# One rolling buffer for loading and splitting the expert weights in a fused decoder layer

## The chip, the cores and the metric

One core of one Trainium2 chip runs the whole program. The metric is the device time of one execution in microseconds. Three runs of the kernel before gave 254.49, 253.25 and 251.37 us, so the median is 253.25 us.

## What is computed

A decoder layer with post-normalisation on a batch of 8 sequences of 112 rows of 256 numbers (`x`), with 375 context rows for each sequence. Three residual steps follow each other, each with a layer norm:

```
x = layernorm(x + self_attention(x))            # causal, linear position bias, W_qk and W_v
x = layernorm(x + cross_attention(x, ctx))      # Wq, Wk, Wv, Wo
top = argmax(x @ gate_w.T + gate_b + expert_bias)          # one expert of 8 for each row
x = layernorm(x + relu(x @ w1[top] + b1[top]) @ w2[top] + b2[top])
```

The weights `w1` (8 x 256 x 1024) and `w2` (8 x 1024 x 256) are fp32, 2 MB for each expert and 16.8 MB in all. The kernel multiplies by them with products of 16-bit halves: each fp32 weight is kept as a high half (fp16, the rounded value) and a low half (bf16, what is left of it).

## The kernel before, in words

The program is one hand-ordered stream for each engine, with semaphores between them. It has three stages.

- **First stage** (about 6 to 50 us): self-attention, `first_attention(n)` on TensorE for n = 0 to 8. Pass n projects sequence n and finishes sequence n - 1. The small products that prepare the folded attention weights lie in between (`prepare`).
- **Second stage** (about 50 to 142 us): cross-attention, `second_attention(n)` for n = 0 to 8. In pass n TensorE does, in this order: transposes of the probabilities of n - 1 (`pcT`), the gate product of n - 3, the query projection of n (`rT`), probabilities times context of n - 1 (`ccT`), scores of n (`sc2`), the output product of n - 1 (`out2`), and then the transposes of `x2` (n - 2), `x1` and the context (n + 1). VectorE makes `y2` from `out2` (line 702) and normalises it (lines 616, 623, GpSimd's 323 and 325, then 628).
- **Third stage** (from about 148 us): routing of rows to experts, and then the expert products in tiles of 128 rows, 11 of them in this run (`slot`), bound by TensorE.

The expert weights are prepared beside the first two stages. They are cut into 32 quarters (4 for each expert, 128 x 1024 fp32, 512 KB). SyncE loads a quarter into `stage`, which has room for four (line 271 for `w1`, 275 for `w2`). ScalarE copies it to `w_hi` as fp16 in two pieces of 512 columns (`split_hi`, called through the helper at line 435). VectorE subtracts that from the staged value and writes `w_lo` in two pieces (`split_lo`, line 642). How many pieces each engine does in a pass stands in four lists:

```
LOW_FIRST = [0, 0, 2, 2, 2, 3, 3, 3, 3]
LOW_SECOND = [4] * B + [6, 2]
HIGH_FIRST = [0, 2, 2, 2, 3, 3, 3, 3, 4]
HIGH_SECOND = [4] * B + [6]
```

Since a slot of `stage` serves every fourth quarter, the load of quarter i waits for both halves of quarter i - 4 (`load_quarter`). In pass n of the second stage ScalarE does one piece between the `rT` and `ccT` copies, two after the `ccT` copy, then the exponentials (line 538) and the copies of `x1T`, `cT` and `x2T`, and then one more piece. VectorE does its four pieces at the end of the pass, after `ln_apply` (line 628) has written `x2`. SyncE's queue also carries the context loads (line 261) and the stores of `x2` (line 279), all in one fixed order. Before the first expert product TensorE waits until all quarters are split.

Of the kernel before, what the change touches and what calls it, by code (L numbers as in the profile page):

```python
# [23 lines left out]
F32 = mybir.dt.float32  # L24
# [14 lines left out]
def decoder_layer(nc, x, ctx_in, w_qk, w_v, slope, wk, w_xv, bv, wq, bq, wo, bo,  # L39
# [21 lines left out]
    with ExitStack() as stack:  # L61
# [11 lines left out]
        w_hi = sb("w_hi", [P, E * WE], F16)  # L73
        w_lo = sb("w_lo", [P, E * WE], BF16)
# [20 lines left out]
        stage = sb("stage", [P, WE])  # L95
        spare = [w[:, (E - 1) * WE:E * WE].bitcast(F32).rearrange("p (n c d) -> p n c d", n=4, c=DC) for w in (w_hi, w_lo)]
        raw_wv, raw_wo, raw_wq, raw_wk = (spare[0][:, n] for n in range(4))
        raw_xv = spare[1][:, 0]
# [93 lines left out]
        def cols2(b, n=S):  # L192
# [9 lines left out]
            stage_in0 stage_in1 stage_in2 stage_in3 hi_ready0 hi_ready1 hi_ready2 hi_ready3  # L202
            lo_ready0 lo_ready1 lo_ready2 lo_ready3
# [3 lines left out]
            pcT_psum pcT_ready ccT_psum ccT_ready out2_psum y2_ready y2_bn y2_agg y2_eps y2_rstd x2_ready x2_stored  # L207
# [6 lines left out]
        s = {n: sem(n) for n in names}  # L214
        c_in = [s[f"ctx_in{u}"] for u in range(CW)]
# [12 lines left out]
        def piece_at(i):  # L228

            return i // 8, i // 2 % 4, i % 2  # L230

        def part(w, e, q, h):

            at = e * WE + q * QW + h * HALF
            return w[:, at:at + HALF]

        def staged(q, h):
            return stage[:, q * QW + h * HALF:q * QW + (h + 1) * HALF]
# [3 lines left out]
        HIGH_FIRST = [0, 2, 2, 2, 3, 3, 3, 3, 4]  # L242
        HIGH_SECOND = [4] * B + [6]
# [6 lines left out]
        @block.sync  # L250
        def _(sp):
            def load(name, dst, src):
                sp.dma_start(dst, src, allow_slow_non_contiguous=True).then_inc(s[name], 16)

            def load_weight(name, dst, src):
                load(name, dst, src.rearrange("(c p) e -> p c e", p=P))

            def load_ctx(b):
                if b >= CW:
                    sp.wait_ge(s["ccT_psum"], b - CW + 1)  # L260
                sp.dma_start(cw[b % CW].rearrange("p c d -> p (c d)"),
                             ctx_in[b].rearrange("(p c) d -> p (c d)", c=KC)).then_inc(c_in[b % CW], 16)

            def load_quarter(i):

                e, q = i // 4, i % 4
                if e:
                    sp.wait_ge(s[f"hi_ready{q}"], 2 * e)
                    sp.wait_ge(s[f"lo_ready{q}"], 2 * e)
                if q < 2:  # L270
                    sp.dma_start(stage[:, q * QW:(q + 1) * QW], w1[e, q * P:(q + 1) * P, :]).then_inc(s[f"stage_in{q}"], 16)
                else:
                    h = q - 2
                    src = w2[e, h * F // 2:(h + 1) * F // 2, :].rearrange("(c p) d -> p c d", p=P)
                    sp.dma_start(stage[:, q * QW:(q + 1) * QW].rearrange("p (c d) -> p c d", d=D), src).then_inc(s[f"stage_in{q}"], 16)

            def store_x2(b):
                sp.wait_ge(s["x2_ready"], b + 1)
                sp.dma_start(x2_rows[b * S:(b + 1) * S, :], x2[b % 2][:, :]).then_inc(s["x2_stored"], 16)

            load("x0_in", x_all[:, 0, :], x[0])
            load("x_in0", x_all[:, 1:4, :], x[1:4].rearrange("b s d -> s b d"))
            load_weight("a_in", raw_wq, wq)
            load_weight("a_in", raw_wk, wk)
            load_quarter(0)
            load("x_in1", x_all[:, 4:B, :], x[4:B].rearrange("b s d -> s b d"))
            load_weight("m_in", raw_wo, wo)
            load_weight("m_in", raw_xv, w_xv)
            for i in range(1, 4):
                load_quarter(i)  # L290
            for b in range(CW):
                load_ctx(b)

            done = 0
            loaded = 4
            for n in range(B + 1):
                done += LOW_FIRST[n]
                while loaded < min(4 + done // 2, 4 * E):
                    load_quarter(loaded)
                    loaded += 1  # L300
            for n in range(B + 2):
# [4 lines left out]
                done += LOW_SECOND[n]  # L306
                while loaded < min(4 + done // 2, 4 * E):
                    load_quarter(loaded)
                    loaded += 1
# [3 lines left out]
        def _(pool):  # L313
# [96 lines left out]
            pool.wait_ge(s["x2_stored"], 16 * B)  # L410
# [22 lines left out]
        def _(act):  # L433
# [3 lines left out]
            pieces = iter(range(PIECES))  # L437

            def split_hi(count):

                for _ in range(count):
                    i = next(pieces, None)
                    if i is None:
                        return
                    e, q, h = piece_at(i)
                    act.wait_ge(s[f"stage_in{q}"], 16 * (e + 1))
                    copy(part(w_hi, e, q, h), staged(q, h)).then_inc(s[f"hi_ready{q}"], 1)
# [73 lines left out]
            for n in range(B + 1):  # L521
# [9 lines left out]
                split_hi(HIGH_SECOND[n] // 4)  # L531
# [12 lines left out]
                split_hi(HIGH_SECOND[n] - HIGH_SECOND[n] // 4 - HIGH_SECOND[n] // 2)  # L544
            copy_x2T(B - 1)
            split_hi(PIECES)
# [32 lines left out]
        def _(dve):  # L579
# [53 lines left out]
            def split_lo(count):  # L633

                for _ in range(count):
# [3 lines left out]
                    e, q, h = piece_at(i)  # L639
                    dve.wait_ge(s[f"hi_ready{q}"], 2 * e + h + 1)  # L640
                    dve.wait_ge(s[f"stage_in{q}"], 16 * (e + 1))
                    dve.tensor_tensor(part(w_lo, e, q, h), staged(q, h), part(w_hi, e, q, h), ALU.subtract).then_inc(s[f"lo_ready{q}"], 1)  # L642
# [46 lines left out]
            for n in range(B + 1):  # L689
# [18 lines left out]
                if n >= 1:  # L708
                    if n >= 3:
                        dve.wait_ge(s["x2_stored"], 16 * (n - 2))  # L710
# [172 lines left out]
        def _(pe):  # L883
# [220 lines left out]
            for q in range(4):  # L1104
                pe.wait_ge(s[f"hi_ready{q}"], 2 * E)
                pe.wait_ge(s[f"lo_ready{q}"], 2 * E)
# [3 lines left out]
            def first_product(e, u, h):  # L1110

                for d in range(DC):
                    at = bass.ds(e * WE + d * F + h * FH, FH)
                    pe.matmul(bank[h][:, :], xgT_hi[u][:, d, :], w_hi[:, at], start=(d == 0), stop=False)  # L1114
                    pe.matmul(bank[h][:, :], xgT_lo[u][:, d, :], w_hi[:, at], start=False, stop=False)  # L1115
                    last = pe.matmul(bank[h][:, :], xgT_hi[u][:, d, :], w_lo[:, at], start=False, stop=(d == DC - 1))  # L1116
# [9 lines left out]
            def second_product(e, u, n, chunks):  # L1126

                for c in chunks:
# [85 lines left out]
```

## Time and profile before

| | us |
|---|---|
| median of three runs | 253.25 |
| the profiled execution, its own time | 251.6 |
| its span | 249.8 |
| TensorE busy (matmul) | 190.2 |
| VectorE busy | 136.9 |
| ScalarE busy | 115.8 |
| GpSimd busy | 70.2 |

Busy time of TensorE includes stretches at half its clock: the mean granted clock over the span is 0.847 of full speed. The profile's own time lies inside the range of the three runs, 1.65 us under their median. To read it, look for the waits that end last in each stage; the totals alone do not tell which of the engines holds up the others.

### The profile page before, as it was taken

What the parts mean: (1) busy time and instruction counts of PE and PEld (TensorE: products, weight loads), DVE (VectorE), ACT (ScalarE), POOL (GpSimd) and SP (SyncE); (2) the same over time, 40 slices, a digit from 0 to 9 for tenths busy, and PEclk for the clock granted to TensorE, in tenths of its full rate; (3) what the DMA queues carried; (4) which work ended last, traced back from release to release, by engine and by line L of the source; (5) the groups of instructions that cost most, each with busy time, mean ns of one, the idle gap of its engine ahead of it and who ended that gap; (6) DMA issues with size and microseconds to landing.
All of it is one profiled execution on the core that took longest, in us unless ns stands there. A gap on an engine that the chain in (4) does not pass through costs nothing.

```text
span 249.8 us, 4380 instructions
## 1 busy us (share of the span) xinstructions
PE 190.2 (76%) x1168; PEld 147.0 (59%) x1169; DVE 136.9 (55%) x397; ACT 115.8 (46%) x316; POOL 70.2 (28%) x125
## 2 busy tenths in 40 slices
PE   7998996856948985679745514698999999999910
PEld 7787785736727873467544314446776666766700
DVE  0249566774354473563738528504677777767640
ACT  2476565646606356265362250035555666655500
POOL 3731333240102021120210100421155454555441
PEclk9999799785895799997985555569999999999985
DMA  5994526455251625434235070100011111101100
GB/s 158 331 282 149 181 85 197 127 161 166 90 180 70 196 80 222 146 123 168 87 101 189 25 247 1 42 21 22 1 45 27 42 31 35 33 23 37 29 25 12
DMA packets 17006, 26.14 MB, mean 105 GB/s; under 512 B 1738, under 2 KB 13284, under 8 KB 16992
## 3 DMA queue, kind: packets, MB, share of 16 engines
q1 hardware_dynamic: 14848, 22.74, 28.5%
q0 software_dynamic: 1472, 2.71, 4.0%
q10 hardware_dynamic: 672, 0.52, 0.7%
q8 instruction: 7, 0.11, 0.2%
q14 instruction: 7, 0.06, 0.1%
HBM read 24.12 MB, written 2.37 MB: 106 GB/s over the span
## 4 chain that ended last, share of the span: by engine, by line
PE 44%; DVE 15%; DMA 14%; issue 6%; ACT 6%; POOL 3%; DVEq 1%; POOLq 0%; SPq 0%; ACTq 0%
PE bank L885 14%; DMA stage<-in_L_ffn_w 14%; DVE w_lo L642 6%; PE bank L1114 5%; PE bank L1115 4%; PE bank L1116 4%; PE bank L1135 3%; PE bank L1123 3%; PE bank L1134 3%; PE bank L1136 3%; ACT w_hi L435 3%; POOL st L325 2%; DVE st L616 2%; DVE y L702 1%; ACT work L435 1%
## 5 line engine op out<-in xcount | busy, mean ns | idle before, releaser
L435 ACT ACTIVATE w_hi<-stage 128x512 f16<-128x512 f32 x64 | 38.0, 623 | 46.3 <-DMA stage<-in_L_ffn_w 46.0
L435 ACT ACTIVATE work<-bank 128x224 f32<-128x224 f32 (+3 forms) x66 | 30.0, 456 | 35.2 <-PE bank L1116 15.6
L642 DVE TENSOR_TENSOR w_lo<-stage,w_hi 128x512 bf16<-128x512 f32 x64 | 41.9, 709 | 1.1 <-ACT w_hi L435 1.0
L323 POOL TENSOR_TENSOR st<-st 112x1 f32<-112x1 f32 (+1 forms) x27 | 7.1, 262 | 116.4 <-DVE st L623 116.4
L570 ACT ACTIVATE work<-bank,b1T 128x128 f32<-128x128 f32 x88 | 26.4, 373 | 17.9 <-PE bank L1123 17.9
L832 DVE CAST work<-work 128x256 f16<-128x256 f32 x44 | 13.5, 307 | 22.2 <-ACT work L570 22.2
L387 POOL DMA_INDIRECT work<-x_rows,idx_in x13 | 15.1, 1164 | 34.1 <-DVE idx_in L811 14.7
L1134 PE MATMUL bank<-w_hi,work 128*128 x88 | 24.0, 273 | 0.2 <-DVE work L834 0.2
L1135 PE MATMUL bank<-w_hi,work 128*128 x88 | 24.0, 273 | 0.0
L1136 PE MATMUL bank<-w_lo,work 128*128 x88 | 24.0, 273 | 0.0
L885 PE MATMUL bank<-m_x,ccT 128*112 128x256 f32 x32 | 10.6, 462 | 16.0 <-ACT ccT L435 16.0
L885 PE MATMUL bank<-work 128*112 128x112 f32 (+2 forms) x72 | 17.3, 365 | 7.1 <-ACT work L530 3.6
L834 DVE TENSOR_TENSOR work<-work 128x256 bf16<-128x256 f32 x44 | 18.8, 428 | 1.5
L1114 PE MATMUL bank<-w_hi,work 128*128 x44 | 17.8, 404 | 2.2 <-DVE work L827 2.2
L885 PEld LDWEIGHTS bank<-m_x,ccT 128*112 128x112 f32 x32 | 6.0, 206 | 20.9 <-ACT ccT L435 19.6
L325 POOL TENSOR_TENSOR st<-st 112x1 f32<-112x1 f32 (+1 forms) x27 | 17.4, 645 | 2.1
L1115 PE MATMUL bank<-w_hi,work 128*128 x44 | 17.7, 402 | 0.0
L1116 PE MATMUL bank<-w_lo,work 128*128 x44 | 17.5, 397 | 0.0
L885 PE MATMUL bank<-pcT,work 125*128 125x112 f32 x96 | 16.8, 343 | 0.2 <-ACT pcT L435 0.2
L885 PEld LDWEIGHTS bank<-pcT,work 125*128 125x128 f32 x96 | 15.9, 256 | 0.5 <-ACT pcT L435 0.4
L406 POOL DMA_INDIRECT out<-work,idx_out x11 | 11.2, 1019 | 16.2 <-DVE work L628 16.2
L885 PEld LDWEIGHTS bank<-work 128*112 128x112 f32 (+1 forms) x72 | 9.6, 177 | 10.0 <-ACT work L530 3.8
(170 smaller groups left out, 359.7 us busy)
## 6 DMA issues: line engine op xcount, KB each, us to landing
stage<-in_L_ffn_w SPq DMA_DIRECT2D x32, 512.0 KB, 4.1
work<-in_ctx SPq DMA_DIRECT2D x8, 375.0 KB
x_rows<-x SPq DMA_DIRECT2D x8, 112.0 KB, 1.9
work<-in_x SPq DMA_DIRECT2D x1, 448.0 KB, 9.0
work<-in_x SPq DMA_DIRECT2D x1, 336.0 KB, 5.1
wqk_s<-in_L_attn_W_qk ACTq DMA_DIRECT2D x1, 256.0 KB, 3.9
w_hi<-in_L_xattn_Wq SPq DMA_DIRECT2D x1, 256.0 KB, 5.6
w_hi<-in_L_attn_W_v ACTq DMA_DIRECT2D x1, 256.0 KB, 6.3
```

The lines of the kernel that those rows point to most:

```text
L325: pool.tensor_tensor(var, var, st[0:rows, 41:42], ALU.pow).then_inc(s[f"y{n}_rstd"], 1)
L435: return act.activation(dst, src, ACT.Copy, scale=scale)
L570: last = act.activation(hid[:, c * P:(c + 1) * P], bank[2 + h][:, k * P:(k + 1) * P], ACT.Relu, bias=b1T[:, bass.ds(e * FC + c, 1)])
L642: dve.tensor_tensor(part(w_lo, e, q, h), staged(q, h), part(w_hi, e, q, h), ALU.subtract).then_inc(s[f"lo_ready{q}"], 1)
L834: dve.tensor_tensor(hid_lo[u][:, at], hid[:, at], hid_hi[u][:, at], ALU.subtract).then_inc(s[f"lo{q}_ready"], 1)
L885: return pe.matmul(dst, lhsT, rhs, start=(k == 0), stop=(k == last))
L1114: pe.matmul(bank[h][:, :], xgT_hi[u][:, d, :], w_hi[:, at], start=(d == 0), stop=False)
L1115: pe.matmul(bank[h][:, :], xgT_lo[u][:, d, :], w_hi[:, at], start=False, stop=False)
L1116: last = pe.matmul(bank[h][:, :], xgT_hi[u][:, d, :], w_lo[:, at], start=False, stop=(d == DC - 1))
L1134: pe.matmul(bank[4 + u][:, 0:D], hi, w_hi[:, at], start=(c == 0), stop=False)
L1135: pe.matmul(bank[4 + u][:, 0:D], lo, w_hi[:, at], start=False, stop=False)
L1136: pe.matmul(bank[4 + u][:, 0:D], hi, w_lo[:, at], start=False, stop=False)
```

## The change

`stage`, `w_hi` and `w_lo` become one tensor `w_all` of 36 slots, each of the size of one fp32 quarter (4 KB in each partition; the total size is the same 144 KB). Quarter i is loaded into slot i + 4. Its halves go to slot i: the high half to the first 2 KB, the low half to the last 2 KB. Slot i held the fp32 data of quarter i - 4, so the high half of i may be written once the first low piece of i - 4 is done, and the low half once its second one is.

- SyncE's loads no longer wait for the halves. Load i waits only until load i - 16 has landed; load 29 also waits for `m_psum`, since the last three slots first hold small weights. Quarters 1 to 15 are issued before the first stage's work needs them, quarters 16 and 17 at once behind them, and from then on two in each round of SyncE's second loop.
- ScalarE rounds a whole quarter (1024 columns) with one instruction, 32 instructions in place of 64. It now waits for `lo_ready`, as well as for the load.
- VectorE's pieces are as before, with one more wait, on its own `lo_ready`.
- `x2_stored` is two semaphores, one for each buffer. The expert products read their halves from `w_all` at other addresses.

```diff
-        w_hi = sb("w_hi", [P, E * WE], F16)
-        w_lo = sb("w_lo", [P, E * WE], BF16)
+        AHEAD = 4
+        w_all = sb("w_all", [P, (4 * E + AHEAD) * QW])
+        w_f16 = w_all[:, :].bitcast(F16)
+        w_bf16 = w_all[:, :].bitcast(BF16)
...
-        stage = sb("stage", [P, WE])
...
+        IN_FLIGHT = 16
+        quarter_sems = [sem(f"quarter_in{i}") for i in range(IN_FLIGHT)]
+        def wait_quarter(e, i):
+            e.wait_ge(quarter_sems[i % IN_FLIGHT], 16 * (i // IN_FLIGHT + 1))
...
+        def high(e, q, at, n):
+            return w_f16[:, bass.ds(e * 2 * WE + q * 2 * QW + at, n)]
+        def low(e, q, at, n):
+            return w_bf16[:, bass.ds(e * 2 * WE + q * 2 * QW + QW + at, n)]
+        def raw(i, at, n):
+            return w_all[:, (i + AHEAD) * QW + at:(i + AHEAD) * QW + at + n]
...
-        HIGH_FIRST = [0, 2, 2, 2, 3, 3, 3, 3, 4]
-        HIGH_SECOND = [4] * B + [6]
+        HIGH_FIRST = [0, 1, 1, 1, 2, 1, 2, 2, 2]
+        HIGH_SECOND = [2] * B + [4]
...
-                if e:
-                    sp.wait_ge(s[f"hi_ready{q}"], 2 * e)
-                    sp.wait_ge(s[f"lo_ready{q}"], 2 * e)
+                if i >= IN_FLIGHT:
+                    wait_quarter(sp, i - IN_FLIGHT)
+                if i == 4 * E - 3:
+                    sp.wait_ge(s["m_psum"], 1)
...
-            for i in range(1, 4):
+            for i in range(1, 8):
                 load_quarter(i)
             for b in range(CW):
                 load_ctx(b)
...
+            for i in range(8, 16):
+                load_quarter(i)
             for n in range(B + 1):
-                done += LOW_FIRST[n]
-                while loaded < min(4 + done // 2, 4 * E):
...
+                if n < B:
+                    load_quarter(16 + 2 * n)
+                    load_quarter(17 + 2 * n)
                 if 1 <= n and n + CW - 1 < B:
                     load_ctx(n + CW - 1)
-                if 1 <= n <= B:
+                if n >= 1:
                     store_x2(n - 1)
...
-                    act.wait_ge(s[f"stage_in{q}"], 16 * (e + 1))
-                    copy(part(w_hi, e, q, h), staged(q, h)).then_inc(s[f"hi_ready{q}"], 1)
+                    if i >= AHEAD:
+                        act.wait_ge(s["lo_ready"], 2 * (i - AHEAD) + 1)
+                    wait_quarter(act, i)
+                    copy(high(i // 4, i % 4, 0, QW), raw(i, 0, QW)).then_inc(s["hi_ready"], 1)
...
-                split_hi(HIGH_SECOND[n] // 4)
...
-                split_hi(HIGH_SECOND[n] - HIGH_SECOND[n] // 4 - HIGH_SECOND[n] // 2)
+                split_hi(HIGH_SECOND[n] - HIGH_SECOND[n] // 2)
...
+                    dve.wait_ge(s["hi_ready"], i + 1)
+                    wait_quarter(dve, i)
+                    if i >= AHEAD:
+                        dve.wait_ge(s["lo_ready"], 2 * (i - AHEAD) + 2)
+                    dve.tensor_tensor(low(i // 4, i % 4, h * HALF, HALF), raw(i, h * HALF, HALF),
+                                      high(i // 4, i % 4, h * HALF, HALF), ALU.subtract).then_inc(s["lo_ready"], 1)
```

The order of instructions moves on two engines. First ScalarE, from the end of one pass of the second stage to the end of the next; `w_hi<-stage` is a high half before, `w_all<-w_all` is one now. Before:

```order
L435 ACTIVATE w_hi<-stage 128x512 [waits stage_in2]
L435 ACTIVATE pcT<-bank 125x336 [waits pcT_psum]
L530 ACTIVATE work<-bank,c_x 128x112 [waits rT_psum]
L530 ACTIVATE work<-bank,c_x 128x112
L435 ACTIVATE w_hi<-stage 128x512 [waits stage_in3]
L435 ACTIVATE ccT<-bank 128x224 [waits ccT_psum]
L435 ACTIVATE w_hi<-stage 128x512 [waits stage_in3]
L435 ACTIVATE w_hi<-stage 128x512 [waits stage_in0]
L538 ACTIVATE pc,st<-bank,st 112x375 [waits sc2_max]
```

The same stretch now, with the line numbers of the changed kernel:

```order
L436 ACTIVATE w_all<-w_all 128x1024 [waits quarter_in1,lo_ready]
L436 ACTIVATE pcT<-bank 125x336 [waits pcT_psum]
L532 ACTIVATE work<-bank,c_x 128x112 [waits rT_psum]
L532 ACTIVATE work<-bank,c_x 128x112
L436 ACTIVATE ccT<-bank 128x224 [waits ccT_psum]
L436 ACTIVATE w_all<-w_all 128x1024 [waits quarter_in2,lo_ready]
L539 ACTIVATE pc,st<-bank,st 112x375 [waits sc2_max]
```

The piece between `rT` and `ccT` is gone, and the piece ahead of the `pcT` copy has become a whole quarter that also waits for VectorE's `lo_ready`. Second SyncE's queue, which issues the loads, around the first `x2` stores. Before:

```order
L275 DMA stage<-in_L_ffn_w 128x4x256 [waits lo_ready2,hi_ready2]
L261 DMA work<-in_ctx 125x768 [waits ccT_psum]
L279 DMA x_rows<-x_0 112x256 [waits x2_ready]
L275 DMA stage<-in_L_ffn_w 128x4x256 [waits lo_ready3,hi_ready3]
L271 DMA stage<-in_L_ffn_w 128x1024 [waits lo_ready0,hi_ready0]
L261 DMA work<-in_ctx 125x768 [waits ccT_psum]
L279 DMA x_rows<-x_1 112x256 [waits x2_ready]
```

Now (the first two rows are quarters 18 and 19, the two behind the store are 20 and 21):

```order
L282 DMA w_all<-in_L_ffn_w 128x4x256 [waits quarter_in2]
L282 DMA w_all<-in_L_ffn_w 128x4x256 [waits quarter_in3]
L267 DMA work<-in_ctx 125x768 [waits ccT_psum]
L286 DMA x_rows<-x_0 112x256 [waits x2_ready]
L278 DMA w_all<-in_L_ffn_w 128x1024 [waits quarter_in4]
L278 DMA w_all<-in_L_ffn_w 128x1024 [waits quarter_in5]
L267 DMA work<-in_ctx 125x768 [waits ccT_psum]
L286 DMA x_rows<-x_1 112x256 [waits x2_ready]
```

No load waits for the halves of an earlier quarter any more; it waits for the landing of the load 16 places ahead of it. On TensorE and VectorE the order of instructions is unchanged.

## Rows read from the trace of the kernel before

**Rows 1.** Chain that ended last, shares of the span by line (the page).

```profile
PE bank L885 14%; DMA stage<-in_L_ffn_w 14%; DVE w_lo L642 6%; PE bank L1114 5%; PE bank L1115 4%; PE bank L1116 4%; PE bank L1135 3%; PE bank L1123 3%; PE bank L1134 3%; PE bank L1136 3%; ACT w_hi L435 3%; POOL st L325 2%; DVE st L616 2%; DVE y L702 1%; ACT work L435 1%
```

**Rows 2.** Costliest groups: operation, shapes, xcount | busy, mean ns | idle before.

```profile
L435 ACT ACTIVATE w_hi<-stage 128x512 f16<-128x512 f32 x64 | 38.0, 623 | 46.3 <-DMA stage<-in_L_ffn_w 46.0
L642 DVE TENSOR_TENSOR w_lo<-stage,w_hi 128x512 bf16<-128x512 f32 x64 | 41.9, 709 | 1.1 <-ACT w_hi L435 1.0
```

**Rows 3.** Chain that ended last, one pass of stage two: start us, us, what.

```profile
100.78 1.29 DVE w_lo L642 x2
...
102.13 3.46 DMA stage<-in_L_ffn_w
...
107.70 0.50 DVE y L702
```

**Rows 4.** Timeline of that pass: start us, us, engine, line [idle before <-releaser].

```profile
101.02 1.50 PE L885 MATMUL bank<-pcT,work 125*128 125x112 f32 x12
...
102.36 1.43 PE L885 MATMUL bank<-work 128*112 128x375 f32 x4
...
106.55 1.12 PE L885 MATMUL bank<-m_x,ccT 128*112 128x256 f32 x4 [2.76 <-ACT ccT L435]
...
110.02 0.70 DVE L628 TENSOR_SCALAR x<-y,st 112x256 f32<-112x256 f32 x1 [0.60 <-POOL st L325]
110.28 0.37 ACT L435 ACTIVATE x2T<-bank 128x224 f32<-128x224 f32 x1
...
110.65 2.48 DVE L642 TENSOR_TENSOR w_lo<-stage,w_hi 128x512 bf16<-128x512 f32 x4
...
111.04 0.47 ACT L435 ACTIVATE pcT<-bank 125x336 f32<-125x336 f32 x1
```

**Rows 5.** Timeline: end of stage one and start of two, ScalarE and VectorE.

```profile
40.85 0.63 ACT L435 ACTIVATE w_hi<-stage 128x512 f16<-128x512 f32 x1 [1.39 <-DMA stage<-in_L_ffn_w]
...
50.06 3.63 DVE L642 TENSOR_TENSOR w_lo<-stage,w_hi 128x512 bf16<-128x512 f32 x3
...
51.19 1.15 ACT L435 ACTIVATE w_hi<-stage 128x512 f16<-128x512 f32 x2 [2.56 <-DMA stage<-in_L_ffn_w]
...
57.86 0.56 ACT L538 ACTIVATE pc<-bank,st 112x375 f32<-112x375 f32 x1
```

**Rows 6.** Timeline: first and last of the eight `y2`, and the tail.

```profile
66.22 0.48 DVE L702 SCALAR_TENSOR_TENSOR y<-bank,st,x1b 112x256 f32<-112x256 f32 x1 [0.32 <-PE bank L885]
...
139.03 0.48 DVE L702 SCALAR_TENSOR_TENSOR y<-bank,st,x1b 112x256 f32<-112x256 f32 x1 [0.90 <-PE bank L885]
...
141.81 0.63 PE L974 MATMUL bank<-ident,x 112*128 112x112 f32 x2 [1.09 <-DVE x L628]
...
147.53 0.92 PE L885 MATMUL bank<-gwT,x2T 128*112 128x8 f32 x4 [5.08 <-ACT x2T L435]
...
148.48 0.22 DVE L740 TENSOR_TENSOR logit<-bank,gb 112x64 f32<-112x64 f32 x1 [5.52 <-PE bank L885]
```

**Rows 7.** By windows: PE, PEld, DVE, ACT, POOL busy, clock, DMA share, GB/s.

```profile
97.83:107.70 9.87, 6.61 (x48) 5.34 (x47) 5.26 (x11) 4.38 (x12) 1.43 (x3) 1.00 0.43 139
45.00:48.00 3.00, 2.93 (x14) 2.45 (x13) 2.81 (x8) 2.18 (x6) 1.47 (x2) 0.65 0.03 12
75.00:84.00 9.00, 8.17 (x34) 7.36 (x35) 4.60 (x10) 4.70 (x13) 1.43 (x3) 0.50 0.27 92
...
12.00:15.00 3.00, 2.89 (x21) 2.52 (x20) 0.68 (x3) 2.15 (x6) 1.75 (x3) 1.00 1.08 338
```

**Rows 8.** Timeline of TensorE where the granted clock is low.

```profile
25.43 0.70 PE L885 MATMUL bank<-pT,work 112*128 112x112 f32 x4 [0.52 <-ACT pT L435]
...
26.58 2.03 PE L885 MATMUL bank<-wvT,work 128*112 128x256 f32 x4
...
33.07 1.12 PE L885 MATMUL bank<-wvT,work 128*112 128x256 f32 x4
...
61.03 2.77 PE L885 MATMUL bank<-pcT,work 125*128 125x112 f32 x12
```

More of the change, by code:

```diff
@@ L93, in decoder_layer @@
         gb = sb("gb", [S, E])
[L95 to L98 removed]
+        spare = w_all[:, (4 * E + AHEAD - 3) * QW:].rearrange("p (n c d) -> p n c d", n=6, c=DC)
+        raw_wv, raw_wo, raw_wq, raw_wk, raw_xv = (spare[:, n] for n in range(5))
         woT = raw_wq
@@ L408, in rows_out @@
                                         y3n[u], None, bounds_check=last_row, oob_is_err=False).then_inc(scattered[u], 16)
-            pool.wait_ge(s["x2_stored"], 16 * B)
+            for u in range(2):
+                pool.wait_ge(s[f"x2_stored{u}"], 16 * B // 2)
             gather(0, 0)
@@ L435, in copy @@
                 return act.activation(dst, src, ACT.Copy, scale=scale)
-            pieces = iter(range(PIECES))
+            quarters = iter(range(4 * E))
             def split_hi(count):
                 for _ in range(count):
-                    i = next(pieces, None)
+                    i = next(quarters, None)
                     if i is None:
                         return
-                    e, q, h = piece_at(i)
-                    act.wait_ge(s[f"stage_in{q}"], 16 * (e + 1))
-                    copy(part(w_hi, e, q, h), staged(q, h)).then_inc(s[f"hi_ready{q}"], 1)
+                    if i >= AHEAD:
+                        act.wait_ge(s["lo_ready"], 2 * (i - AHEAD) + 1)
+                    wait_quarter(act, i)
+                    copy(high(i // 4, i % 4, 0, QW), raw(i, 0, QW)).then_inc(s["hi_ready"], 1)
             def load(name, dst, src):
@@ L638, in split_lo @@
                         return
[L639 to L642, printed above, removed]
+                    i, h = i // 2, i % 2
+                    dve.wait_ge(s["hi_ready"], i + 1)
[4 more added lines that the diff above has]
+                                      high(i // 4, i % 4, h * HALF, HALF), ALU.subtract).then_inc(s["lo_ready"], 1)
             def prepare(n):
@@ L1103, in _ @@
             pe.wait_ge(s["b2_in"], 16)
-            for q in range(4):
-                pe.wait_ge(s[f"hi_ready{q}"], 2 * E)
-                pe.wait_ge(s[f"lo_ready{q}"], 2 * E)
+            pe.wait_ge(s["hi_ready"], 4 * E)
+            pe.wait_ge(s["lo_ready"], PIECES)
             used = pe.value_load(slots_used[0:1, 0:1], min_val=TILES, max_val=SLOTS)
@@ L1112, in first_product @@
                 for d in range(DC):
[L1113 to L1116, printed above, removed]
+                    pe.matmul(bank[h][:, :], xgT_hi[u][:, d, :], high(e, d, h * FH, FH), start=(d == 0), stop=False)
+                    pe.matmul(bank[h][:, :], xgT_lo[u][:, d, :], high(e, d, h * FH, FH), start=False, stop=False)
+                    last = pe.matmul(bank[h][:, :], xgT_hi[u][:, d, :], low(e, d, h * FH, FH), start=False, stop=(d == DC - 1))
                 last.then_inc(s[f"pre{h}_psum"], 1)
```

39 lines of the change are left out of this document (11 added, 28 removed).

## The prediction

> **What bounds the kernel now.** I read the chain of waits first. By line [rows 1] it gives 14% of the span to the transfer of expert weights into `stage`, about 34 us, as much as to all fp32 products of the attention. The groups [rows 2] say who sits in that time: ScalarE is idle for 46.0 us ahead of its high halves, released by the load. The chain through one pass of the second stage [rows 3] shows the loop. VectorE finishes two low pieces (1.29 us), which frees a slot. The load takes 3.46 us; then come ScalarE's high piece (0.62 [rows 2]), its copy of `ccT`, TensorE's `out2`, which had idled 2.76 us for that copy (1.12 [rows 4]), and VectorE starts `y2` at 107.70, whose layer norm leads to the next low pieces. One quarter of load latency lies on the path in every pass, although the DMA engines are less than half busy (0.43 over this pass, 139 GB/s, where 338 GB/s are reached between 12 and 15 us [rows 7]). The eight `y2` start from 66.22 to 139.03 us [rows 6], so seven passes take 72.81 us, 10.4 us each. No engine is full in a pass: TensorE works 6.61 us of 9.87 at full clock, VectorE 5.26, ScalarE 4.38 [rows 7]. The third stage waits for no load: TensorE's expert products carry its chain [rows 1].
>
> **What goes, and what stands in its place.** The load's wait for freed slots goes. Is the data then there in time? At 338 GB/s [rows 7] a 512 KB quarter takes 1.6 us. Ahead of quarter 8 lie about 8 MB (inputs, small weights, eight quarters, three context blocks), so it lands near 28 us and quarter 11 near 33; ScalarE wants them after 42 us. Quarters 20 and up are issued two in each pass, at least five ahead of ScalarE, some 20 us or more, against a landing in a few us. I count no wait on loads.
>
> But a new wait appears. ScalarE has rounded 12 quarters when the second stage begins, and in pass n it rounds quarters 12 + 2n (behind the `ccT` copy) and 13 + 2n (at the pass's end). The second one writes into slot 13 + 2n, which holds the fp32 data of quarter 9 + 2n, so it waits for `lo_ready` at 19 + 4n. VectorE has done 18 + 4n pieces before its own four in pass n. So each pass ends with ScalarE waiting for the first low piece of the same pass, and VectorE does that piece only after `ln_apply`. Behind ScalarE's quarter are queued the `pcT` copy and, behind that, `ccT` on TensorE. The other quarter of the pass needs 17 + 4n, long done. In the first stage the lists give ScalarE's needs (at most 15 pieces) one pass or more ahead.
>
> **The new loop, from rows.** From the start of `y2` (107.70) to `ln_apply` (110.02) 2.32 us; to the first low piece (110.65) 0.63; that piece about 0.68, since four take 2.48; the signal 0.05 [rows 3, 4]. Then the whole-quarter copy, which the trace before doesn't show. Lower bound: one 512-column copy, 0.62; upper bound: two of them, 1.24 [rows 2]. A second copy back to back adds 0.52 (two in 1.15, [rows 5]), and a fixed part is saved, so I take 1.05, with 0.95 until the `pcT` copy may start. That copy 0.49. Then `ccT` until `sc2` may start 1.34 (101.02 to 102.36), `sc2` 1.43, less about 0.17 by which the next product starts early, 1.26, and `out2` up to `y2` 1.15 [rows 3, 4]. Sum: 2.32 + 0.63 + 0.68 + 0.05 + 0.95 + 0.49 + 1.34 + 1.26 + 1.15 = 8.87; with a little for VectorE's extra wait, 9.0 us for each of six passes. In the seventh VectorE has its four low pieces and then six more (`LOW_SECOND[8]`) ahead of the last `y2`: 2.95 + 10 x 0.62 + 0.1 = 9.3 us. Together 63.3 against 72.81: 9.5 us saved.
>
> **Up to the first `y2`.** ScalarE's wait of 1.39 us ahead of 40.85 us goes [rows 5]. It does two quarters there (2.0) in place of three pieces and the wait (two pieces 1.15, the wait, and 0.63: 3.1): 1.1 saved. In the other passes of the first stage TensorE doesn't wait for ScalarE's pieces, and two quarters in place of three pieces cost 0.4 us under cover of the projection; with that cover gone it would be 0.8 in all. At the stage's end four pieces and a wait of 2.56 become 2.0 us, and VectorE's three low pieces, spread over 3.63 us, fit into 1.9 [rows 5]. The clock is 0.65 between 45 and 48 us [rows 7], behind the hole at 40 us; without it about 0.6 is saved. Walking the order through, `y1` of the last sequence comes at 46.7, its low pieces and `ln_apply` end at 50.65, the maximum is ready at 51.15, and the first exponential of stage two starts at 51.2 where it stood at 57.86 [rows 5]: 6.7 saved. From there with rows at full clock: exponential and two copies to 52.5, quarter 13 to 53.5, `pcT` copy to 53.9, `ccT` to 55.4, `sc2` to 56.9, `out2` to 58.0. The first `y2` starts at 58.0 in place of 66.22: 8.2 us.
>
> **The tail.** From the last `y2` to the logits it takes 9.45 us now [rows 6], because ScalarE waits for one more load ahead of the last `x2T` copy. Now all quarters have landed, and its last two quarters need `lo_ready` 55, done before `y2`. What remains is 2.78 until the transposes (141.81), 0.63 for them, 0.37 for the copy [rows 4], 0.92 for the gate: 4.7. Saved: 4.75. Routing, the last six low pieces behind it and the expert products keep their instructions and operand sizes; I count them at nothing. Its TensorE lines hold 25% of the chain, some 62 us [rows 1]; if the new addresses cost them anything, each per cent would be 0.6 us, either way.
>
> **Sum.** 8.2 + 9.5 + 4.75 = 22.45 us off the profiled 251.6, thus 229.15. That is at full clock.
>
> **The clock.** It takes the granted clock of the rows. Before, low stretches were half hidden behind the load wait; now `ccT`, `sc2` and `out2` of each pass all lie on the path. At 1.2 GHz `ccT` took 2.77 us (61.03) against 1.50 [rows 4, 8], and all three would add about 3.6 to a pass. After 75 us the clock was at 0.50 for 9 us and TensorE busy for 8.17 of them; in the pass from 97.83 it stayed at 1.00 with 6.61 of 9.87 busy [rows 7]. So I can't say which passes will fall. I allow two falls of about 3.6 us, costing 1.8 each: 3.6. The largest hole in TensorE's loop shrinks from 2.76 us [rows 4] to about 1.9 (ahead of `ccT`), and TensorE is busy for 6.61 of 9.0 us.
>
> By the Trainium skill (TensorE: Matmul & The Clock Gate, Part 1: the HAM clock gate) the low clock is the default and sustained activity releases it; only idling brings it back. By that rule the shorter hole would keep the clock up through the stage, and nothing would be allowed. The rows disagree in one place: at 26.58 us four products take 2.03 us, where the same ones take 1.12 at 33.07, after a wait of only 0.52 us [rows 8]. So I keep the allowance, and list the rule's outcome as a rival.
>
> Forecast: 229.15 + 3.6 = 232.75 for an execution like the profiled one, 18.85 less than it. Off the median of 253.25 that is 234.4.
>
> **Rivals.**
> - *The clock never falls in stage two.* For it: 97.83 to 107.70 us ran at full clock with longer holes. Against: it was low at 61 and at 75 to 84 us [rows 7, 8]. 253.25 - 22.45 = 230.8. Chance 0.18. This is the outcome that the skill's rule gives.
> - *ScalarE isn't held by `lo_ready`.* Then the loop is closed by TensorE and the copies ahead of the gate: 7.45 us from gate to gate (6.61 us of TensorE [rows 7], and some 0.8 in which it waits for the exponential and the `x2T` copy), and six passes save 9.3 more, 225.1. The counts above speak against it. Chance 0.08.
> - *Several more falls, or the whole-quarter copy near its upper bound and more on the path than I see*, 240 to 248 us: each fall 1.8, the copy 0.2 a pass. Chance 0.08.
> - *The loads still hold it up.* If SyncE's queue or the landing order brings the quarters late, ScalarE waits 3 to 4 us a pass as now, and only the tail and part of the first stage are won: 248 to 254. Against: the lead of 20 us. Chance 0.07.
> - *Slower.* TensorE stays at half clock through the second stage. Then each of eight passes costs 3.6 more: 28.8 - 22.45 = 6.35 lost, 259.6. It decides from six of eight passes on (22.45 / 3.6 = 6.2). For it: the pass from 75 us was low throughout [rows 7]. Against: the denser work. Chance 0.05.
>
> **Numbers.** The forecast itself has 0.54, its own range 231 to 240 us. Range for 8 in 10: 226 to 246 us (forecast, clock rival, most of the third, some of the second). About 2% is what a measurement of this kernel can tell from no change, 5 us here: faster 0.54 + 0.18 + 0.08 + 0.08 = 0.88, same 0.07, slower 0.05.
>
> **What the changed profile should show.** No idle time of ScalarE on loads (46.0 before), at most 1 or 2 us. ScalarE idle some 1.3 us ahead of one whole-quarter copy in each pass, released by VectorE's low piece. The copy at 1.05 us. `y2` from 58 to 121 us, 9.0 us apart, longer where the clock is low. Logits 4.7 us behind the last `y2`. Third stage as long as before, 101.3 us from the logits (148.48 [rows 6]) to the end of the span. DMA near its full rate until about 45 us. I would be wrong if the loop closed without the low piece (then 7.5 us apart), if a load still released ScalarE, or if the clock rather than the waits set the pass.

## The result, and the profile after

| | before | after |
|---|---|---|
| median of the runs, us | 253.53 (251.37 to 254.49) | 241.78 (241.02 to 245.77) |
| profiled execution, us | 251.6 | 241.77 (span 240.0) |
| first `y2` starts at | 66.22 | 60.25 |
| eighth `y2` starts at | 139.03 | 134.56 |
| logits at | 148.48 | 139.38 |

The changed kernel takes 0.954 of the time before (95% interval 0.946 to 0.962), four runs each: 11.7 us less, where 18.85 were forecast. Where the runs of a kernel lie on two levels a few us apart, as in several experiments below, a median is over all of them, and a ratio is over the lower level and given only where several runs lie on it. 241.78 lies in the range (226 to 246), but not for the reason of the main forecast: it is the case of several more falls of the clock, which had a chance of 0.08.

Between the two profiled executions 9.8 us went: 5.97 ahead of the first `y2`, 4.63 in the tail (9.45 to 4.82) and 0.7 in the third stage, while the seven passes became longer, 72.81 to 74.31. The waits on loads are all gone, and the loop that they held up has not become shorter.

Costliest groups of the changed kernel, in the form of [rows 2]: line, engine, operation, out<-in, count, then busy and mean ns, and the idle time ahead.

```profile
L645 DVE TENSOR_TENSOR w_all<-w_all 128x512 bf16<-128x512 f32 x64 | 41.7, 709 | 0.0
L436 ACT ACTIVATE w_all<-w_all 128x1024 f16<-128x1024 f32 x32 | 33.0, 1048 | 16.1 <-DVE w_all L645 16.1
...
L889 PE MATMUL bank<-pcT,work 125*128 125x112 f32 x96 | 21.0, 402 | 15.4 <-ACT pcT L436 15.4
```

ScalarE's 46.0 us of waiting for loads [rows 2] have become 16.1, all of them for VectorE's low piece. The whole-quarter copy takes 1048 ns. The third row is `ccT`: TensorE idles 15.4 us ahead of it, for the `pcT` copy that is queued behind ScalarE's wait.

One pass of the changed kernel in the timeline, as in [rows 4] (start, us, engine and line, idle time ahead and its releaser):

```profile
92.93 0.48 DVE L706 SCALAR_TENSOR_TENSOR y<-bank,st,x1b 112x256 f32<-112x256 f32 x1 [0.32 <-PE bank L889]
...
95.87 2.48 DVE L645 TENSOR_TENSOR w_all<-w_all 128x512 bf16<-128x512 f32 x4
...
96.59 1.06 ACT L436 ACTIVATE w_all<-w_all 128x1024 f16<-128x1024 f32 x1 [1.90 <-DVE w_all L645]
97.55 0.43 ACT L436 ACTIVATE pcT<-bank 125x336 f32<-125x336 f32 x1
...
98.03 2.66 PE L889 MATMUL bank<-pcT,work 125*128 125x112 f32 x12 [1.76 <-ACT pcT L436]
...
100.49 2.05 PE L889 MATMUL bank<-work 128*112 128x375 f32 x4
...
102.38 1.02 PE L889 MATMUL bank<-m_x,ccT 128*112 128x256 f32 x4
...
103.45 0.48 DVE L706 SCALAR_TENSOR_TENSOR y<-bank,st,x1b 112x256 f32<-112x256 f32 x1 [0.32 <-PE bank L889]
```

Read it in two halves. From `y2` to the start of `ccT` it takes 5.10 us, and the forecast's terms for this stretch add up to 2.32 + 0.63 + 0.68 + 0.05 + 0.95 + 0.49 = 5.12. From `ccT` to the next `y2` it takes 5.42 us where the rows at full clock gave 1.34 + 1.26 + 1.15 = 3.75. All of the difference lies in `ccT` (2.66 in place of 1.50) and `sc2` (2.05 in place of 1.43): the granted clock is 1.00 through the hole of 1.76 us, falls 0.3 us into `ccT`, and is 0.50 from 98.33 to 101.70. By windows (duration, busy times of PE, PEld, DVE, ACT and POOL, granted clock, DMA share, GB/s), for the first pass, two in the middle, the last and the tail:

```profile
60.25:71.86 11.61, 8.50 (x42) 6.79 (x41) 5.36 (x11) 4.76 (x11) 1.44 (x3) 0.71 0.47 149
71.86:82.40 10.54, 8.27 (x48) 6.53 (x47) 5.37 (x11) 4.75 (x12) 1.43 (x3) 0.84 0.46 143
...
92.93:103.45 10.52, 8.26 (x48) 6.80 (x47) 5.26 (x12) 4.93 (x12) 1.43 (x3) 0.84 0.47 145
124.31:134.56 10.25, 6.04 (x27) 4.96 (x25) 7.59 (x16) 4.28 (x8) 0.74 (x2) 0.73 0.04 12
134.56:139.38 4.82, 2.79 (x12) 1.93 (x10) 2.71 (x7) 2.60 (x4) 0.74 (x2) 0.50 0.09 27
```

No pass ran at 1.00, as the pass of [rows 7] did; five in the middle take 10.37 to 10.54 us each at about 0.84, a part of the pass at 1.2 GHz and the rest at 2.4. The clock fell in each of the seven.

The hand-over from stage one to stage two, by the changed kernel's timeline, is the third place:

```profile
48.47 1.09 POOL L325 TENSOR_TENSOR st<-st 112x1 f32<-112x1 f32 x1
48.47 3.64 DVE L645 TENSOR_TENSOR w_all<-w_all 128x512 bf16<-128x512 f32 x3
...
49.78 1.06 ACT L436 ACTIVATE w_all<-w_all 128x1024 f16<-128x1024 f32 x1 [1.48 <-DVE w_all L645]
...
50.12 1.43 POOL L334 TENSOR_TENSOR x1b<-work,b_x 112x256 f32<-112x256 f32 x2
...
52.92 0.57 ACT L539 ACTIVATE pc<-bank,st 112x375 f32<-112x375 f32 x1 [2.08 <-DVE st L699]
```

VectorE's three low pieces still take 3.64 us, as in [rows 5], though no load can hold them now. The forecast had them fit into 1.9. GpSimd works beside them; experiment five asks whether that is the reason.

### The profile page after: what moved, and what is told of

Same layout as the page of the kernel before. It is cut to its first block, busy times and chain, and to the rows that moved or that the text cites. A ratio compares the mean times of both kernels' runs of the same rounds, so it can differ in the third digit from the quotient of the medians.

```text
span 240.0 us, 4338 instructions
## 1 busy us (share of the span) xinstructions
PE 188.8 (79%) x1158; PEld 147.0 (61%) x1169; DVE 137.0 (57%) x397; ACT 112.9 (47%) x284; POOL 70.3 (29%) x125
## 4 chain that ended last, share of the span: by engine, by line
PE 49%; DVE 14%; SPq 9%; DMA 8%; issue 7%; ACT 6%; POOL 4%; DVEq 1%; POOLq 0%; ACTq 0%
PE bank L889 20%; DMA w_all<-in_L_ffn_w 8%; PE bank L1116 6%; DVE w_all L645 4%; PE bank L1117 4%; ACT w_all L436 4%; PE bank L1125 3%; PE bank L1138 3%; PE bank L1136 3%; PE bank L1137 3%; PE bank L1118 3%; SPq L267 3%; SPq L278 3%; POOL st L325 2%; DVE st L617 2%
## 5 line engine op out<-in xcount | busy, mean ns | idle before, releaser
L436 ACT ACTIVATE work<-bank 128x224 f32<-128x224 f32 (+3 forms) x66 | 30.0, 456 | 38.2 <-PE bank L901 16.1
L645 DVE TENSOR_TENSOR w_all<-w_all 128x512 bf16<-128x512 f32 x64 | 41.7, 709 | 0.0
L436 ACT ACTIVATE w_all<-w_all 128x1024 f16<-128x1024 f32 x32 | 33.0, 1048 | 16.1 <-DVE w_all L645 16.1
L889 PE MATMUL bank<-pcT,work 125*128 125x112 f32 x96 | 21.0, 402 | 15.4 <-ACT pcT L436 15.4
L889 PEld LDWEIGHTS bank<-pcT,work 125*128 125x128 f32 x96 | 19.2, 302 | 16.6 <-ACT pcT L436 16.6
L889 PE MATMUL bank<-work 128*112 128x112 f32 (+2 forms) x72 | 20.9, 422 | 4.6 <-DVE work L796 3.5
L1136 PE MATMUL bank<-w_all,work 128*128 x88 | 24.0, 273 | 0.3 <-DVE work L838 0.2
L1138 PE MATMUL bank<-w_all,work 128*128 x88 | 24.0, 273 | 0.0
L1137 PE MATMUL bank<-w_all,work 128*128 x88 | 24.0, 273 | 0.0
L699 DVE TENSOR_REDUCE st<-bank 112x1 f32<-112x375 f32 x8 | 4.4, 547 | 29.2 <-PE bank L889 29.2
L1116 PE MATMUL bank<-w_all,work 128*128 x44 | 17.4, 396 | 2.9 <-DVE work L831 2.2
L1117 PE MATMUL bank<-w_all,work 128*128 x44 | 17.3, 393 | 0.0
L889 PEld LDWEIGHTS bank<-work 128*112 128x112 f32 (+1 forms) x72 | 11.4, 205 | 8.7 <-DVE work L796 3.6
L1118 PE MATMUL bank<-w_all,work 128*128 x34 | 13.4, 394 | 0.0
L1125 PE MATMUL bank<-ident,work 128*128 128x128 f32 x88 | 13.3, 273 | 0.0
```

Source lines behind the costliest of these rows:

```text
L436: return act.activation(dst, src, ACT.Copy, scale=scale)
L645: dve.tensor_tensor(low(i // 4, i % 4, h * HALF, HALF), raw(i, h * HALF, HALF), high(i // 4, i % 4, h * HALF, HALF), ALU.subtract).then_in ...
L889: return pe.matmul(dst, lhsT, rhs, start=(k == 0), stop=(k == last))
L1116: pe.matmul(bank[h][:, :], xgT_hi[u][:, d, :], high(e, d, h * FH, FH), start=(d == 0), stop=False)
L1117: pe.matmul(bank[h][:, :], xgT_lo[u][:, d, :], high(e, d, h * FH, FH), start=False, stop=False)
L1118: last = pe.matmul(bank[h][:, :], xgT_hi[u][:, d, :], low(e, d, h * FH, FH), start=False, stop=(d == DC - 1))
```

## The experiments

Three questions are open. Is it the wait for the low piece that keeps the loop from shrinking? If so, through its length, or through the clock behind the hole? And what stretches the low pieces? The first four runs shared a chip and its runs of the kernel before (median 254.35), the last four another (253.12).

**One: a fifth slot ahead.** With `AHEAD = 5` each quarter's halves go into a slot whose fp32 data was read a quarter earlier. Room for it comes from small buffers that are free by then. The result computed is the same.

```diff
-        AHEAD = 4
+        AHEAD = 5
...
-        b2_raw = sb("b2_raw", [E, D])
...
-        bv_wide = sb("bv_wide", [P, DC, S])
-        bo_row = sb("bo_row", [1, D])
...
+        bv_wide = x2T
...
+        b2_raw = pc[0:E, 0:D]
+        bo_row = pcT.rearrange("p c n -> p (c n)")[0:1, 0:D]
```

> One slot more (37), so that ScalarE's second quarter of a pass needs lo_ready 17 + 4n, which VectorE reached a pass earlier; three small tensors share space with others to make room, nothing else differs. Theory A (the wait for the pass's first low piece closes the loop, and the hole that it makes in TensorE ahead of ccT lets the clock fall): ScalarE no longer idles for a low piece (16.1 us in the changed kernel), a pass takes 7.5 us in place of 10.5, ccT takes 1.5 us in place of 2.4 to 2.7, total 222 to 227 us. Theory B (the clock falls once in each pass whatever ScalarE waits for, and TensorE's 8.3 us of work at that clock set the pass): the idle goes but a pass takes about 8.8 us, total about 232 us.

Measured: 218.60 us (217.62 to 218.74), 0.860 of before (0.855 to 0.865), less than the 222 to 227 expected, since a pass takes 6.85 us and not 7.5. Two of its costliest groups:

```profile
L436 ACT ACTIVATE w_all<-w_all 128x1024 f16<-128x1024 f32 x32 | 33.1, 1050 | 0.0
...
L889 PE MATMUL bank<-pcT,work 125*128 125x112 f32 x96 | 13.5, 295 | 1.3 <-ACT pcT L436 1.3
```

Its windows, for a pass in the middle and the last one:

```profile
82.66:89.51 6.85, 6.35 (x48) 5.42 (x47) 5.26 (x12) 4.93 (x12) 1.43 (x3) 1.00 0.64 212
103.22:111.94 8.72, 4.50 (x31) 3.59 (x29) 7.50 (x16) 6.40 (x11) 0.74 (x2) 1.00 0.22 73
```

ScalarE's 16.1 us are gone, TensorE works 6.35 of 6.85 us at full clock, and the loop is now TensorE's own. The wait is what held it: 10.52 - 6.85 = 3.7 us a pass. This run alone doesn't say how much of that is the wait and how much the clock. The last pass is bound by VectorE's ten low pieces.

**Two: one quarter less in stage one.** The same lag of five, with 36 slots: ScalarE rounds one quarter less in the first stage and one more in the last group, so that each later one needs a low piece that is long done.

```diff
-        HIGH_FIRST = [0, 1, 1, 1, 2, 1, 2, 2, 2]
-        HIGH_SECOND = [2] * B + [4]
+        HIGH_FIRST = [0, 1, 1, 1, 2, 1, 2, 2, 1]
+        HIGH_SECOND = [2] * B + [5]
```

> The same wait removed by the schedule: the changed kernel with ScalarE one quarter less ahead (HIGH_FIRST ends with 1, HIGH_SECOND with 5), 36 slots as before. Theory A: passes of 7.5 us, but the last one gains less since VectorE's low pieces there now need a quarter rounded in the same pass; 223 to 229 us. Theory B: about 233 us. If the buffer space itself mattered and not the wait, this would stay at 242 us while the run with 37 slots falls.

Measured: 215.39 to 221.22 us, median 219.21. In the profiled execution (221.22) ScalarE's idle time ahead of its 32 copies is 0.1 us. Its passes in the middle take 6.85 to 7.24 us, for instance:

```profile
76.32:83.18 6.86, 6.36 (x48) 5.42 (x47) 5.26 (x11) 4.94 (x12) 1.43 (x3) 1.00 0.76 250
```

The slot itself isn't needed: two numbers in the lists do the same work as 4 KB more on each partition.

**Three: fill the hole, keep the wait.** TensorE transposes a constant eight times into a bank that is free, ahead of its wait for `pcT`. The dummy products add work and change no result; ScalarE's wait stays.

```diff
+    FILL = 8
...
                 if k >= 0:
+                    warm_up(FILL)
                     pe.wait_ge(s["pcT_ready"], k + 1)
```

> The wait stays; TensorE does eight idle transposes of 128x128 into the bank of ccT (1.8 us at full clock) in the hole of 1.76 us ahead of ccT in every pass. Theory A: the clock stays at full speed, ccT takes 1.5 and sc2 1.4 us, a pass takes 8.9 to 9.1 us in place of 10.5, total 231 to 234 us, which is what was forecast for the changed kernel at full clock. If the fall has another cause, the pass stays at 10.5 us or grows, 242 us or more.

Measured: 232.19 us over all four runs (228.35 to 235.75); the two of the lower level, 228.35 and 230.55, are 0.904 of before (0.895 to 0.913). The eight products took 1.04 us, where 1.8 was expected. The profile is that of the execution of 228.35. The group of the whole-quarter copies:

```profile
L437 ACT ACTIVATE w_all<-w_all 128x1024 f16<-128x1024 f32 x32 | 33.0, 1049 | 16.1 <-DVE w_all L646 16.1
```

TensorE in the timeline of a pass, from the dummy products on:

```profile
78.87 1.04 PE L1079 MATMUL bank<-ident 128*128 128x128 f32 x8
80.80 1.59 PE L890 MATMUL bank<-pcT,work 125*128 125x112 f32 x12 [0.89 <-ACT pcT L437]
82.22 1.43 PE L890 MATMUL bank<-work 128*112 128x375 f32 x4
83.49 1.02 PE L890 MATMUL bank<-m_x,ccT 128*112 128x256 f32 x4
```

The windows of that pass and of the last:

```profile
75.69:84.55 8.86, 7.47 (x56) 6.30 (x55) 5.26 (x11) 4.93 (x12) 1.43 (x3) 1.00 0.54 177
...
111.14:121.13 9.99, 6.70 (x35) 5.47 (x33) 7.58 (x16) 4.28 (x8) 0.74 (x2) 0.76 0.04 12
```

ScalarE waits as long as in the changed kernel, to the tenth of a us, and yet all passes but the last take 8.86 to 8.87 us: the forecast's sum of rows at full clock was 8.87. So of the 3.7 us between 10.52 and 6.85, 1.65 are the clock and 2.0 the wait. In the last pass a hole of 2.56 us was left behind the dummy products, and `ccT` took 2.64 us again. The runs of 233.83 and 235.75 us had a mean granted clock of 0.91 and 0.92, this one 0.93; that the filled hole kept the clock in them too isn't shown.

The hole's length alone isn't the rule: [rows 7] had a pass at 1.00 with a hole of 2.76 us ahead of `out2` [rows 4], and in the changed kernel each hole of 1.76 us ahead of `ccT` was followed by the low clock. Nor do the instructions alone decide it. In stage one, which this edit doesn't touch, the changed kernel's mean granted clock is 0.66 between 26 and 31 us, where four products that start at 26.34 take 1.78 us; here the same four, behind the same waits of about 0.75 and 0.42 us, start at 26.46 and take 1.12, and the clock stays at 1.00. The prediction had set such a fall in the kernel before beside a wait of 0.52 us [rows 8]. Without it stage one's last `y` comes at 45.31, not 46.83, so 1.5 us of this execution's lead aren't the edit's.

**Four: the wait behind work that doesn't need it.** The second quarter moves behind the `rT` copies of the next pass, where its low piece is nearly done.

```diff
                 if n >= 1:
+                    split_hi(1)
                     act.wait_ge(s["ccT_psum"], n)
...
-                split_hi(HIGH_SECOND[n] - HIGH_SECOND[n] // 2)
+                if n == B:
+                    split_hi(2)
```

> The changed kernel with the pass's second quarter moved behind the rT copies of the next pass, so that the pcT copy is not queued behind the wait for the low piece; the wait itself stays, now ahead of the ccT copy. Theory A (what is queued behind the wait matters, not the wait alone): ccT starts when rT is done, the low piece is there by then, a pass takes 7.5 to 8.0 us, total 223 to 229 us. If any wait of ScalarE for the low piece closes the loop, a pass stays above 9 us and the total above 232 us.

Measured: 213.56 to 220.62 us, median 219.89, three of the four runs at 219 or more. In the profiled execution (220.62) ScalarE's idle time for low pieces is 4.6 us. TensorE in its timeline:

```profile
76.56 0.86 PE L972 MATMUL bank<-ident,work 125*128 125x125 f32 x6 [0.89 <-DMA work<-in_ctx]
...
79.61 1.50 PE L891 MATMUL bank<-pcT,work 125*128 125x112 f32 x12
```

The passes in the middle take 6.85 to 7.96 us; in the two longest (7.96 and 7.59) TensorE waits 0.89 and 0.51 us for the next context block, a load that longer passes had covered. So a mere reordering on ScalarE gives about the same as a slot more: the wait was dear for the `pcT` copy queued behind it.

**Five: GpSimd later.** GpSimd waits until stage one's low pieces are done before it loads `b2_rows` and computes `x1b`.

```diff
+            pool.wait_ge(s["lo_ready"], sum(LOW_FIRST))
             pool.wait_ge(s["b2_stored"], 16)
```

> The changed kernel, but GpSimd waits for VectorE's 18 low pieces of the first stage before it issues the load of b2_rows and the first two bias additions. In the changed kernel VectorE's last three low pieces before the second stage take 3.64 us (48.47), one of them 2.4, as they did before the change (3.63), while GpSimd is busy on two bias additions of 0.7 us. Theory C (GpSimd's operations hold up VectorE's): the three take 1.9 to 2.2 us, the first exponential of the second stage and the first y2 come 1.5 to 1.7 us earlier, and with a smaller hole in TensorE there the clock may stay up for another 1 to 2 us; passes stay at 10.5 us; total 238 to 240.5 us. If something else stretches the piece, nothing moves, 241.8 us.

Measured: 239.99 us (238.91 to 242.32, six runs), 0.955 of before (0.948 to 0.961). Its timeline at the hand-over:

```profile
46.91 1.89 DVE L646 TENSOR_TENSOR w_all<-w_all 128x512 bf16<-128x512 f32 x3
...
49.61 0.57 ACT L540 ACTIVATE pc<-bank,st 112x375 f32<-112x375 f32 x1 [0.33 <-DVE st L700]
49.70 1.42 POOL L334 TENSOR_TENSOR x1b<-work,b_x 112x256 f32<-112x256 f32 x2
...
49.97 3.51 DVE L646 TENSOR_TENSOR w_all<-w_all 128x512 bf16<-128x512 f32 x4
```

The three pieces now take 1.89 us, and the four beside `x1b` take 3.51 where four take 2.48 [rows 4]: the stretch has moved with GpSimd's work. It is one piece that is long, and it ends with the additions. In the changed kernel the third piece runs from 49.67 to 52.11, 2.44 us where its like take 0.68, and the additions end at 51.55 (50.12 + 1.43). In this run the first of the four runs from 49.97 to 51.68, 1.71 us, and the additions end at 51.12. Each piece ends 0.56 us behind the second addition, in the kernel before too (53.69 and 53.13). So a piece caught by the additions isn't done before they are, and the earlier it starts the longer it gets: by 1.76 us there, by 1.03 here.

The Trainium skill (SBUF — State Buffer, the section "SBUF: two separate sides") has VectorE and GpSimd contend for a shared pair of ports, which one instruction holds to its end, if VectorE's has two SBUF inputs and GpSimd's reads SBUF. The traces agree: the subtraction reads two operands from SBUF, and in all three it ends 0.56 us behind the additions. In the changed kernel the piece starts before the first addition, 0.16 us into the issue of the `b2_rows` load (49.51). Whether that issue can hold a piece by itself isn't shown: an issue of 0.67 us at 40.91 left the three pieces from 39.26 at 1.90 us, but the third had begun before it.

From the last `y` of stage one to the first `y2` it takes 11.64 us (45.27 to 56.91) in place of 13.42 (46.83 to 60.25). The 1.8 us all lie ahead of the first exponential. Behind it the two are equal (7.30 and 7.33): this run's `ccT` starts 0.63 us later, behind the stretched piece, and wins 0.66 back at the full clock. That the first `y2` comes 3.34 us earlier isn't all GpSimd's doing: stage one ran without a fall here, as in experiment three (granted clock 1.00 from 20.00 to 45.27, against 0.94 from 20.00 to 46.83), and ended 1.56 us earlier. The medians differ by 1.8 us (239.99 and 241.78), no more than the runs scatter.

**Six: the whole-quarter rounding undone.** Two copies of 512 columns again, the rest as changed.

```diff
-                    copy(high(i // 4, i % 4, 0, QW), raw(i, 0, QW)).then_inc(s["hi_ready"], 1)
+                    copy(high(i // 4, i % 4, 0, HALF), raw(i, 0, HALF))
+                    copy(high(i // 4, i % 4, HALF, HALF), raw(i, HALF, HALF)).then_inc(s["hi_ready"], 1)
```

> Whole-quarter rounding alone undone: each quarter is copied with two instructions of 512 columns at the same place. By the rows a pair takes 1.15 us in place of 1.05, so a pass grows by 0.1 us and ScalarE's copies in the first stage by as much: 242.5 to 243.5 us in place of 241.8. If larger copies were an important part of the gain, it would be 245 us or more.

Measured: 241.21 us (238.53 to 244.44, six runs), 0.953 of before (0.946 to 0.961). The group of ScalarE's copies:

```profile
L436 ACT ACTIVATE w_all<-w_all 128x512 f16<-128x512 f32 x64 | 35.9, 620 | 15.9 <-DVE w_all L646 15.9
```

ScalarE is busy 2.9 us more (35.9 against 33.0), some 0.09 a quarter, and the total doesn't show it: it lies below the 242.5 to 243.5 expected. This part of the change is worth nothing that can be measured here.

**Seven: loads that wait again.** In the new buffer, each load waits until both halves of the quarter four before it are made, in the old order of SyncE.

```diff
-                if i >= IN_FLIGHT:
-                    wait_quarter(sp, i - IN_FLIGHT)
+                if i >= 4:
+                    sp.wait_ge(s["hi_ready"], i - 3)
+                    sp.wait_ge(s["lo_ready"], 2 * (i - 3))
...
```

> The rolling buffer and the new order on ScalarE kept, but the loads wait for both halves of the quarter four before, in the order of the kernel before. This is the change without its free loads. Theory A: ScalarE waits for a load again at the end of each pass, behind two low pieces (1.3 us) and a landing (3.5 us), and the pcT copy is queued behind that: 2.95 + 1.3 + 3.5 + 0.95 + 0.49 and then 3.75 us of TensorE at full clock or 5.4 at low clock, 13 to 14.6 us a pass, total 259 to 271 us, slower than before. If the free loads were worth only what the whole change gained, it would be about 253 us.

Measured: 300.57 us in one run, far outside what was expected. Its timeline through a pass:

```profile
126.47 2.48 DVE L652 TENSOR_TENSOR w_all<-w_all 128x512 bf16<-128x512 f32 x4
127.82 0.35 SPq L279 DMA_DIRECT2D w_all<-in_L_ffn_w  x1
...
131.45 1.06 ACT L443 ACTIVATE w_all<-w_all 128x1024 f16<-128x1024 f32 x1 [6.18 <-DMA w_all<-in_L_ffn_w]
132.41 0.43 ACT L443 ACTIVATE pcT<-bank 125x336 f32<-125x336 f32 x1
...
132.90 2.90 PE L896 MATMUL bank<-pcT,work 125*128 125x112 f32 x12 [6.03 <-ACT pcT L443]
135.59 1.69 PE L896 MATMUL bank<-work 128*112 128x375 f32 x4
137.12 1.02 PE L896 MATMUL bank<-m_x,ccT 128*112 128x256 f32 x4
```

Its passes take 14.7 to 16.4 us, where 13 to 14.6 were expected, and the stretches that the expectation left out grew too: by 16.0 us ahead of the first `y2` (76.29) and by 8.0 in the tail (12.84). Two low pieces, some 3.6 us of load, the copy, `pcT`, `ccT`, `sc2` and `out2` all stand in one line here. In the kernel before, the load's wait stood ahead of the copy of `ccT`, with `ccT` and `sc2` already running beside it [rows 3, 4], which is why it had cost so much less. So this run is no image of the kernel before. It shows that with the new lists on ScalarE the loads must run free, and what each us ahead of `pcT` costs.

**Eight: one and five together.**

> The run with five slots ahead, together with GpSimd's wait of the run before last. Theories A and C together: passes of 6.9 us as with five slots ahead, first y2 1.6 us or more earlier, total 214 to 217 us against 218.6. If the two don't add, 218 to 219 us.

Measured: 213.51 us (213.17 to 214.92, six runs), 0.849 of before (0.844 to 0.854): the lowest median here, below both kernels. Its windows for the first pass, the tail and the third stage:

```profile
57.23:63.64 6.41, 5.76 (x42) 4.83 (x41) 5.36 (x11) 4.47 (x11) 1.44 (x3) 1.00 0.47 137
...
106.62:111.44 4.82, 1.55 (x6) 1.11 (x6) 2.71 (x7) 0.36 (x1) 0.74 (x2) 0.54 0.08 24
111.44:211.80 100.36, 79.37 (x563) 55.68 (x563) 60.67 (x212) 41.45 (x122) 39.02 (x57) 0.89 0.10 27
```

From the last `y` of stage one (46.51) to the first `y2` (57.23) it takes 10.72 us, against 14.92 in experiment one (47.61 to 62.53): the hole of 2.62 us ahead of the `pc` transposes there is 0.86 us here, and the clock is up in the first `ccT` (1.59 us, where experiment one had 2.77). GpSimd's wait gave 1.8 us of the hand-over in experiment five and gives 4.2 here, and no later pass takes it back; another 1.1 us come from stage one, which again ran without a fall. The third stage takes 100.36 us here and 100.62 in the changed kernel, and is now nearly half the span.

## Why the prediction was right and wrong

- *No waits on loads.* Right: none ahead of the copies, and experiment seven shows what they would cost.
- *A new wait for the first low piece of the same pass, with the `pcT` copy and `ccT` behind it.* Right in place: the hole ahead of `ccT` is 1.76 us (1.9 estimated); ScalarE's own idle time is 1.90 a pass, more than the 1.3 forecast. Experiments one and two take it away, experiment four takes the `pcT` copy from behind it, and the passes go down to about 6.9 us, some in experiment four up to 7.96. The rival that ScalarE isn't held there fell; its loop would have been 6.85 us, not 7.45, as TensorE works 6.35 of it and waits 0.5 for the `x2T` copy.
- *8.87 us a pass from rows, 9.0 taken.* Right at full clock: experiment three shows 8.87, pass after pass. The copy took 1.05, as forecast.
- *The clock allowance: "I allow two falls of about 3.6 us, costing 1.8 each".* This is the step that failed: the number of falls, not the cost of one. The clock fell in all seven passes. The cost was 1.5 to 1.7 us in each of the five in the middle (against 8.87), 2.7 in the first and about 1.0 in the last (10.25 against 9.3), 11.8 in all. The seven passes took 74.31 us against 63.3 + 3.6 = 66.9 forecast, 7.4 of the 9.0 us by which 241.77 exceeds 232.75. The reasoning was that a shorter hole should bring fewer falls than before, which compared only lengths. Filling the hole took the falls away (experiment three); what makes a hole of 1.76 us bring one and another of 2.76 not stays open. The rival with no fall fell for the same reason. The Trainium skill's rule (TensorE: Matmul & The Clock Gate, Part 1: the HAM clock gate) that idling brings the low clock back agrees with experiment three, where filling part of the idle time kept `ccT` at 1.59 us; what failed was the outcome drawn from it, that 1.76 us of idle time in each pass would do no harm.
- *The first `y2` at 58.0.* It came at 60.25. The failed term is "VectorE's three low pieces, spread over 3.63 us, fit into 1.9": the forecast had the spread go together with the waits on loads, and it belongs to GpSimd, as experiment five shows. That is 1.75 of the 2.25 us. The other 0.5 lies behind the first exponential, 7.33 us where 6.8 were forecast at the full clock: the clock fell here too, and `ccT` took 2.23 us in place of 1.5.
- *The tail at 4.7 us, the third stage unchanged.* Right: 4.82, and 100.62 against 101.3.

Sum of the misses in the profiled execution: 2.25 + 7.4 + 0.1 - 0.7 = 9.05 us, the whole gap. That the time lies in the range at all is owed to the range's width: the forecast's own ended at 240 us, and the case that came had 0.08.

Open stays why each fall comes where it does: no run varied the hole's length at fixed work, one pass of the kernel before kept full clock across a longer hole, and stage one fell in some executions and not in others.

## What to carry to other kernels

Taking away a wait hands the loop to the next one: count, for each queued copy, which piece of the same pass it needs, and move what others wait for (here the `pcT` copy) ahead of it, or lag the need by one more piece; here two numbers in a list, a reordering or a slot took off another 9%, more than the change itself. Price a hole in TensorE's loop twice, once for its length and once for the products behind it at the low clock, in every pass, and try to fill it before you trust that it is too short to matter. When two engines' rows overlap and one is longer than its like elsewhere, suspect the neighbour before the data.

## What the runs showed of the hardware that was not expected

- A hole of 1.76 us in TensorE's work, once in each middle pass of 10.5 us, was followed by the low clock every time in the profiled execution (`ccT` 2.66 us in place of 1.50). With eight small transposes of 1.04 us in it, leaving 0.89, the granted clock was 1.00 in six passes one behind the other.
- The same products behind the same waits of about 0.7 and 0.4 us ran at the low clock in one execution (1.78 us) and at the full one in another (1.12).
- VectorE's 128x512 subtraction takes 0.68 us; one that met GpSimd's two additions of `x1b` (1.43 us) took 1.71 to 2.44 us and ended 0.56 us behind them, in each of three traces.
- The 128x1024 copy on ScalarE takes 1.05 us against 0.62 for 128x512, so that halving it costs only 0.09 a quarter when the two go back to back.
